# Four moved or thinned pieces of work in an eight-core, four-layer model kernel

### What is the reference?

```python
# layer 0 attention: a recurrence with one decay per head and state, 16 heads of 64
h = alpha * h + k[:, None] * v[None, :];  o = q @ h;  y = (o * silu(xn @ Wg.T + bg)) @ WO.T + bO
# layer 0 FFN: a shared and 8 routed experts, hidden width 1024, top 2
total = silu(x @ w1_shared) @ w2_shared + sum(cw[:, e] * (silu(x @ w1[e]) @ w2[e]) for e in range(8))
# layer 1 FFN: 16 experts, hidden width 256, top 4 in the best 2 of 4 groups
y += ((silu(x @ W1[e].T + b1[e]) * (x @ W3[e].T + b3[e])) @ W2[e].T + b2[e]) * we
# layer 2 FFN: 32 experts, hidden width 128, top 6
out += we * ((silu(x @ Wg[e].T) * (x @ Wu[e].T)) @ Wd[e].T)
# layer 3 attention: a selective state space block, 512 channels, 16 states
delta = softplus(u @ W_delta + b_delta)
h = exp(delta * A) * h + delta * B * u;  y = sum(h * C, over states) + u * D_param
y = (y * silu(res)) @ W_out
```

### What was edited?

- In a0 the eight weight pieces of f0's first unit and four of its second, which ACT and DVE split in spare time of head pairs 3 to 7, become four pieces of the first unit, one in each of pairs 4 to 7. The other eight are split in f0, during its first unit.
- In f0 the scale of unit 0 comes in unit 2 at its third group; it was in unit 3. The others stay.
- In f1 and f2 the tail units have one dummy matmul each at first (4 units and 7 units) and then none (4 and 7); all had two. The transposition of the routing weights (`turn_at`) comes one group later in f1 and one unit later in f2.
- In a3 PE makes three, then a fourth step's inputs ahead of the first spread of C; C is spread two ahead of the loop where it was four, and in the loop inputs come before a spread. VectorE makes the second `du3`, at step 4; it was GpSimd. ACT's copies of C, the second softplus and the second turned copy move by a step or so to match.

```diff
-        A0_SPARE = [[], [], [], [("up", 0, 0)], [("up", 0, 1), ("up", 0, 2)], [("up", 0, 3), ("dn", 0, 0)],
-                    [("dn", 0, 1), ("dn", 0, 2), ("dn", 0, 3), ("up", 1, 0), ("up", 1, 1)], [("up", 1, 2), ("up", 1, 3)]]
...
-                for kind, u, g in A0_SPARE[n]:
-                    (f0.high_up if kind == "up" else f0.high_dn)(act, u, g)
+                if n >= 4:
+                    f0.high_up(act, 0, n - 4)
...
-                for kind, u, g in A0_SPARE[n]:
-                    (f0.low_up if kind == "up" else f0.low_dn)(dve, u, g)
+                if n >= 4:
+                    f0.low_up(dve, 0, n - 4)
...
-                return {"f1": (3, 0), "f2": (4, 0)}[self.p]
+                return {"f1": (3, 1), "f2": (5, 0)}[self.p]
...
-                                keep_clock(pe, 2, bank=0)
+                                keep_clock(pe, 1 if s < f.units + f.lag - f.lead + 2 else 0, bank=0)
...
-                        if f.split and 0 < u and u + 1 < f.units:
+                        if f.split and u + 1 < f.units:
                             self.high_up(act, u + 1, g)
-                        if f.split and u:
+                        if f.split:
                             self.high_dn(act, u, g)
...
-                        if f.split and 0 < u and u + 1 < f.units:
+                        if f.split and u + 1 < f.units:
                             self.low_up(dve, u + 1, g)
...
-                        if f.split and u:
+                        if f.split:
                             self.low_dn(dve, u, g)
...
-                        if g == 1 and u == 3:
-                            scale(0)
-                        if g == 1 and u >= 3:
+                        if f.split:
+                            if u >= 2 and g == (2 if u == 2 else 1):
+                                scale(u - 2)
+                        elif g == 1 and u >= 3:
+                            if u == 3:
+                                scale(0)
                             scale(u - 2)
...
-            inputs(0)
-            inputs(1)
+            for q in range(3):
+                inputs(q)
             rows_of_c()
-            for q in range(BC_AHEAD):
-                if q >= 2:
-                    inputs(q)
-                spread_c(q)
-                if q == 1:
-                    delta(1)
+            inputs(3)
+            for j in range(C_AHEAD):
+                spread_c(j)
+            delta(1)
             for q in range(STEPS + SUM_LAG - 1):
-                if q < PAIRS - BC_AHEAD:
-                    spread_c(q + BC_AHEAD)
-                if q % PAIRS == 3 and q < STEPS - PAIRS:
+                if q % PAIRS == (4 if q < PAIRS else 3) and q < STEPS - PAIRS:
                     turn_du(q // PAIRS + 1)
+                if q + BC_AHEAD < STEPS:
+                    inputs(q + BC_AHEAD)
+                if q < PAIRS - C_AHEAD:
+                    spread_c(q + C_AHEAD)
                 if q in (PAIRS - 3, 2 * PAIRS - 3):
                     delta(q // PAIRS + 2)
-                if q + BC_AHEAD < STEPS:
-                    inputs(q + BC_AHEAD)
...
-            C_WITH = {2: [0], 3: [1], 4: [2, 3], 5: [4], 6: [5], 7: [6, 7]}
+            C_WITH = {3: [0], 4: [1], 5: [2, 3], 6: [4, 5], 7: [6, 7]}
...
+                    if q == 4:
+                        dve.wait_ge(sem("a3_delta"), 2)
+                        dve.tensor_tensor(du3[:, 1, :], d3[:, 1, :], u3[:, 1, :], ALU.mult).then_inc(sem("a3_du"), 1)
...
-                if ct + 1 < KT and j == (3 if ct == 0 else 2):
+                if 0 < ct < KT - 1 and j == 2:
                     pool.wait_ge(sem("a3_delta"), ct + 2)
```

More of the change, by code:

```diff
@@ L1745, in build @@
         DA, HB = len(dA3), len(hb3)
-        BC_AHEAD, DG_LOW, SUM_LAG = 4, 2, 3
+        BC_AHEAD, C_AHEAD, DG_LOW, SUM_LAG = 4, 2, 2, 3
         state_bank = [4, 5, 6, 7]
@@ L1953, in a3_act @@
                     take_c(c)
-                if ct + 1 < KT and j == (3 if ct == 0 else 1):
+                if ct + 1 < KT and j == (4 if ct == 0 else 1):
                     softplus(ct + 1)
-                if ct + 1 < KT and j == PAIRS - 1:
+                if ct + 1 < KT and j == (6 if ct == 0 else 7):
                     take_turned(ct + 1)
@@ L2036, in a3_dve @@
                 if ct + 1 < KT:
-                    if j == (3 if ct == 0 else 2):
+                    if j == (4 if ct == 0 else 2):
                         softplus(ct + 1)
+                    if q == 4:
+                        dve.wait_ge(sem("a3_delta"), 2)
+                        dve.tensor_tensor(du3[:, 1, :], d3[:, 1, :], u3[:, 1, :], ALU.mult).then_inc(sem("a3_du"), 1)
                     if j == 6:
```

### What did one profiled run look like?

One profiled execution on the slowest core, in us unless ns is written; L12 is line 12 of the kernel. 1 busy time (PEld: TensorE's weight loads), 2 busy tenths in 40 slices (PEclk: granted clock), 3 DMA queues, 4 the chain that ended last, 5 costly groups with the idle time before them and its releaser, 6 DMA issues.

```text
span 636.9 us, 15917 instructions; the slowest of 8 cores (631.2 to 636.9 us)
## 1 busy us (share of the span) xinstructions
PE 598.5 (94%) x5389; PEld 556.4 (87%) x5389; DVE 411.0 (65%) x1009; ACT 309.3 (49%) x745; POOL 90.1 (14%) x120
## 2 busy tenths in 40 slices
PE   8799888999999999889999999999999999999997
PEld 7798787989999988789999865689999879989997
DVE  1677675788788467669988265479977358961101
ACT  2823332564464255547765134368654557713331
POOL 0122210002534000000000100000100056630100
PEclk9999898999999999999999999999999989999999
DMA  8723333393432025533853031028953100220960
GB/s 231 267 68 134 134 134 133 117 352 137 146 108 80 35 75 192 200 133 144 336 202 130 4 133 67 2 70 262 328 180 140 41 26 2 68 64 10 316 242 9
DMA packets 14284, 86.84 MB, mean 136 GB/s; under 512 B 1596, under 2 KB 2302, under 8 KB 6014
## 3 DMA queue, kind: packets, MB, share of 16 engines
q1 hardware_dynamic: 14206, 85.83, 38.6%
HBM read 85.62 MB, written 0.20 MB: 135 GB/s over the span
## 4 chain that ended last, share of the span: by engine, by line
PE 78%; DVE 8%; issue 7%; ACT 5%; DVEq 0%; POOL 0%; ACTq 0%; POOLq 0%
PE ps L275 33%; PE ps L189 5%; PE ps L755 5%; PE ps L1151 5%; PE ps L1839 4%; PE ps L416 3%; PE ps L1853 2%; PE ps L455 1%; PE ps L1504 1%; PE ps L1326 1%; PE ps L1302 1%; PE ps L1793 1%; PE ps L1292 1%; PE ps L1559 1%; PE ps L282 1%
## 5 line engine op out<-in xcount | busy, mean ns | idle before, releaser
L189 PE MATMUL ps<-mean_sb 128*128 128x128 f32 x448 | 64.4, 288 | 4.0 <-DVE HT L1429 1.6
L189 PEld LDWEIGHTS ps<-mean_sb 128*128 128x128 f32 x448 | 58.3, 201 | 7.3 <-issue 7.1
L2009 DVE TENSOR_TENSOR_SCAN hb<-dA,h,ps 128x256 f32<-128x256 f32 x64 | 42.6, 726 | 8.4 <-PE ps L1839 7.4
L1174 ACT ACTIVATE f0raw<-ps 128x516 f32<-128x516 f32 x36 | 21.8, 608 | 43.6 <-PE ps L275 43.4
L1255 POOL TENSOR_TENSOR HT<-HT,f0scaled 128x516 f32<-128x516 f32 x8 | 27.0, 3374 | 96.9 <-DVE f0scaled L1208 96.7
L1179 ACT ACTIVATE f3hid<-ps,vecs 128x130 f32<-128x130 f32 x64 | 20.1, 365 | 33.3 <-PE ps L755 33.3
L1839 PE MATMUL ps<-dg,dt 128*128 128x256 f32 x128 | 33.9, 391 | 0.0
L225 ACT ACTIVATE SQ<-XC 128x258 f32<-128x258 f32 (+1 forms) x17 | 7.1, 420 | 54.5 <-DVE XC L248 54.3
L1206 DVE SCALAR_TENSOR_TENSOR f3scaled<-ps,vecs,f3rows 128x130 f32<-128x130 f32 x16 | 4.9, 348 | 43.9 <-PE ps L1151 36.3
L755 PE MATMUL ps<-XN,ring 128*128 128x130 f32 x256 | 30.0, 275 | 0.7 <-DVE XN L240 0.7
L1151 PE MATMUL ps<-f3hid,ring 128*128 128x130 f32 x256 | 30.0, 274 | 0.0
(11 more groups left out here) (766 smaller groups left out, 2071.8 us busy)
## 6 DMA issues: line engine op xcount, KB each, us to landing
ring<-in_w_f_up SPq DMA_DIRECT2D x33, 1024.0 KB, 6.3
ring<-in_w_f_dn SPq DMA_DIRECT2D x25, 1024.0 KB, 7.8
ring<-in_w_a SPq DMA_DIRECT2D x8, 706.0 KB, 17.0
ring<-in_w_a SPq DMA_DIRECT2D x8, 577.5 KB, 4.3
f2rowsb<-f_rows SPq DMA_DIRECT2D x1, 2193.0 KB, 19.9
f2rowsa<-f_rows SPq DMA_DIRECT2D x1, 1548.0 KB, 12.7
f1rowsb<-f_rows SPq DMA_DIRECT2D x1, 1032.0 KB, 12.7
ring<-in_w_a SPq DMA_DIRECT2D x1, 1024.0 KB, 13.4
```

Source lines behind the costliest of these rows:

```text
L189: pe.matmul(ps[:, bank, 0:P], x, x, start=True, stop=True)
L1174: act.activation(self.raw[G % 3], self.bank_pair(G), ACT.Silu).then_inc(self.sem("sig"), 1)
L2009: ins = dve.tensor_tensor_scan(hb3[q % HB][:, i, :], dA3[q % DA][:, i, :], state_in(q)[:, i, :], h03[:, ct, n:n + 1], ALU.mult, ALU.add)
```

### What were the times without the change?

| what | value |
|---|---|
| time, median of 3 runs | 647.95 us (638.95 to 694.96) |
| the profiled execution | 638.47 us |
| its span on the slowest core | 636.9 us (cores: 631.2 to 636.9) |
| PE busy | 598.5 us, 94% |
| DVE busy | 411.0 us, 65% |
| ACT busy | 309.3 us, 49% |
| POOL busy | 90.1 us, 14% |
| granted PE clock, mean of each core | 0.989 to 0.997 |
| share of PE in the chain that ended last | 78% |

### What was predicted before the run?

TensorE was taken to bound the kernel, busy 94% of the span. Terms 2.4 + 3.9 + 3 + 2.1 + 2 + 0.5 = 13.9 us, 11 taken from the profiled 638.5 us, gave 628 us, range 619 to 640.

### Faster or slower?

Change in run time: -1.7%.

The kernel after takes 626.67 us (median of 4 runs, 626.3 to 627.8); the kernel before takes 643.45 us (median of 4 runs, 636.18 to 694.96). The ratio of undisturbed executions is 0.9825, 95% interval 0.9802 to 0.9848: 1.75% faster. Some executions, of before and of three experiments (`spare_old`, `c_copies`, `delta_first`), ran with a lower granted clock on one die or both; they are left out of the ratios, and that is why the medians with them differ more than the ratio says. The profiled executions are the fair pair: 638.47 and 626.3 us, spans 636.9 and 624.8 us.

What follows compares the result with a forecast made beforehand.

Steps and rivals of the forecast that it cites:

- 2.4 and 3.9 us: Tails of f1 and f2: gains counted for taking out 12 of 16 and 21 of 28 dummies.
- the term of 3 us: End of a0: with one weight piece left, TensorE's 1.7 us wait and part of the half clock behind it go.
- forecast as free: f0's first unit: the eight pieces come back where VectorE had slack, with no loss expected.
- the earlier scale: f0: it takes away TensorE's wait, counted as 2.1 us.
- The later transposition of the routing weights: f1 and f2: the later turn was counted as a gain of 0.5 us.
- The step that failed: a3: the scan idles 3.99 us for its inputs; half was counted as gain, 2 us.
- C and the GpSimd diagonals then limit: a3: the reason given for counting only half of the scan's idle 3.99 us, 2 us.
- the 2.9 us that had been held back from the sum: Whole kernel: part of the 13.9 us expected to be lost in waits that now show, leaving 11 us.
- What had been feared: Eight pieces delay f0's second unit and routing 5 us; thinner tails halve the clock in normalisations behind: about 641 us.

Runs made afterwards that it cites:

- spare_old: Kernel after with a0's twelve spare weight pieces back in pairs 3 to 7 and none in f0's first unit: 630.04 us, ratio to before 0.9867.
- c_copies: Kernel after with ScalarE's last three copies of C in a3 behind the decays of steps 7, 8 and 9: 626.71 us, ratio to before 0.9816.
- delta_first: Kernel after with ScalarE's last three C copies behind later decays and PE's delta product ahead of inputs and spread: undisturbed executions 625.31 and 627.14 us.

### Why was the prediction right, and which step of it was not?

The change made the kernel 1.75% faster: 626.67 us, against 638.5 us for the profiled execution before. 628 us had been forecast, with 13.9 us of terms of which 11 were counted. Cut at the same instruction of each block, the traces of the two slowest cores differ by 12.1 us.

The main cause is that TensorE bounds the kernel and the change takes 33 unread matmuls (dummies) from the tails of f1 and f2: 5.6 us, the largest part. With two dummies put back behind every tail unit, and nothing else, the kernel took 632.8 us, 6.1 us more; the block of f1 grew by 1.85 us and that of f2 by 3.75. Forecast had been 2.4 and 3.9 us, from 0.22 us for a dummy in the chain of waits, less what VectorE's 1.0 us a unit would hide in f2; that working gives 2.6 and 4.1, and no reason was given for the 0.2 us less in each. f2 came out close to it, and by its mechanism: 1.02 us for a unit with one dummy, 0.73 us for one without, 1.17 with two. f1 was 0.55 us too high: its first tail units with one dummy stand 1.94, 1.77 and 1.82 us apart, hardly less than with two (2.13, 1.88 and 1.86), as their outputs take 1.55 and 1.60 us where they took 1.43. TensorE waits a little for VectorE, whose three operations of 0.6 us a unit the sum had left out for f1.

The second largest part is at the end of a0 and in f0. Five weight pieces on VectorE stood ahead of the addition for which TensorE waited 1.7 us; taking four of them away had been given 3 us, for the wait and for clock lost behind it. With the five pieces back, the time from the mask to the next pair's first operation was 5.31 us and not 3.38, so the wait alone is worth 1.9 us. The clock is real too: with five pieces the slowest core had a granted clock of 0.78 from 90 to 99 us (in the kernel before and in that run alike), and with one piece 1.00. What it cost was not measured by itself. With the pieces back the kernel took 630.04 us, about 3 us more, so the term of 3 us is of the right size, but that difference also holds 1.6 us at a lower clock at the end of a1 on the slowest core, which may be chance. The eight pieces moved to f0's first unit, forecast as free, cost 0.5 us there (f0 113.5 us with them in a0, 114.0 with them in f0), and the earlier scale, forecast at 2.1 us from TensorE's wait, gave 2.3.

The later transposition of the routing weights had been put at 0.5 us, without a row behind it, and gave 2.0: with the dummies as before and the later turn, f1 took 83.53 us against 84.50 and f2 86.53 against 87.58. TensorE had waited 0.7 and 1.0 us in front of the transposition, and both waits are gone; the remaining 0.3 us are not traced.

The step that failed is a3. Half of the scan's idle 3.99 us was forecast as gain. With a3 alone put back as it was, the kernel took 624.55 us, so this part of the change costs 2.1 us, and 2.26 us by the block (75.50 against 73.24 us on every core). The idle time did go, but it was not at the limit. GpSimd makes the diagonals (the matrices of B by which TensorE makes a step's inputs) for steps 5 to 7 between its multiplications by C, and so starts them behind the first copy of C. They did not come sooner with the inputs: the first of them started 23.3 us behind the block's start, where it had been 22.6, as the first copy of C came later too. TensorE now reached the inputs of steps 6 and 7 early and stood in front of them for 0.3 and 0.8 us, and for 0.7 us more in front of step 8, for the turned copy (ScalarE's copy of the transposed delta times u); with a3 as before it waits for neither diagonals nor turned copy there. Queued behind these waits stood the spreads of C (the matmuls that bring C to all partitions) and the delta product (the matmul ahead of the next softplus), so the delta product started at 35.5 us and not 33.7. It held ScalarE's softplus, that held the decays (the factors of the scan) of step 10, and VectorE, scanning almost without a gap from there, carried 1.9 us to the end.

With GpSimd's diagonals made while it waited for C anyway, the block fell to 73.96 us and the kernel to 624.89 us. That gives back 1.54 of the 2.26 us. Of the other 0.7, half comes behind the last scan and has no cause that a run shows; the cause of the rest was not tested either. Putting ScalarE's last copies of C behind later decays, the first idea, changed nothing (75.51 us), and the delta product put ahead of the inputs, together with those later copies, left the block at 75.03 us, with the last copy now waiting 2.09 us for its spread, so it does not tell what the product's place alone is worth. It was also foreseen, in the prediction's words, that "C and the GpSimd diagonals then limit"; the error was to read a shared limit as half a gain, where it left none and the new order had a price.

a3 before to after shows +1.3 us and not +2.26, because five of eight cores of before stood at 74.19 us and three at 73.24, by a lower granted clock at the head of the block, which is told below.

That the total came so near is in part luck. The miss in a3, more than 4 us by its block, was covered by the 2.9 us that had been held back from the sum, by 1.5 us more from the transposition, and by 0.8 us ahead of a0 that no part of the change explains.

What had been feared did not happen: f0's second unit was not delayed by 5 us (the block fell by 1.8), and no normalisation behind a thinned tail lost its clock: a2, behind f1's tail, took 49.75 us against 49.74, and a3, behind f2's, took its least time of before, 73.24 us, on all eight cores once its own part of the change was undone.

Two rules of the Trainium skill bear on this. By its page "TensorE: Matmul & The Clock Gate", section "Architectural detail: the array is 16× 32×32, not 1× 128×128", ScalarE and VectorE are strictly first in, first out; the trace agrees: ScalarE waited 1.09 and 1.16 us for spreads with its last copies of C while the decays of step 8 stood behind them, and with those copies placed later step 8 started at 34.6 us and not at 37.3. By its page "Trainium Architecture — The Big Picture", section "The five engines, in one table", GpSimd is two times slower than VectorE on streaming elementwise work; here one diagonal of 128x256 took 0.61 us on GpSimd and 0.41 on VectorE (which read B from PSUM), so the direction agrees and the ratio is 1.5.

### What carries over to other kernels?

A matmul kept only to hold the clock costs up to its full time (0.22 us for each here) where TensorE is the engine that others wait for; look in the chain of waits whether it stands back to back with real work, take it out there, and check that the clock behind holds. Before counting it in full, see whether another engine then sets the pace of a unit. Before giving an idle stretch of another engine as gain, find the item that comes last for the steps behind it and ask whether its own start moves; if not, the work that used to fill the wait is now queued behind it, and the block can get longer. Where an engine waits for its first input anyway, put its independent work there: moving six operations of GpSimd into such a wait gave 1.5 us.

### What did the runs show of the hardware that was not expected?

TensorE stood still in the scores of head pair 5 for 0.8 to 1.8 us, waiting for nothing that the profile shows, on seven of eight cores in the profiled execution of before and on three of eight in that of after. In the six kernels with one part of the change altered it was four to six cores, so the mean of a0 over the cores moves with it by chance. This is the row of PE's timeline in the kernel after, core 0:

```profile
69.79 0.59 PE L413 MATMUL ps<-q,k 64*128 64x1 f32 x4 [1.66 <-issue]
```

Around its end the granted clock fell (0.85 over the stretch from 67.3 to 78.5 us on core 7 of before, 1.00 in the pairs around it), and four records of the outputs took 2.01 us in the chain, 1.06 in the other pairs, so that a core that met it took about 3 us more in a0: 81.8 to 83.5 us against 78.4 to 79.2 in the kernel after. On core 7 of before the stretch from 66 to 74 us has two packets of the DMA queue for instructions beside a weight load, but no run tests whether they are the cause. It moves the slowest core by as much as a whole part of this change and is left open. A second such place is the end of a1: neither of the two kernels compared here lost clock there, but in five of the six others one to four cores did (0.86 from 258 to 270 us on core 7 with the spare pieces back) and took 59.75 us for a1 where the others took 58.16.

In a3's head the granted clock of before differs between cores at the same work. The windows of 8 us from 14 us behind the cut, core 7 and core 2 (us, then busy time and count of PE, PEld, DVE, ACT, POOL, then the clock):

```profile
510.19:518.19 8.00, 6.89 (x38) 5.47 (x37) 5.51 (x15) 2.88 (x7) 3.47 (x6) 0.79 0.05 20
```

```profile
510.10:518.10 8.00, 6.47 (x45) 5.11 (x43) 5.51 (x15) 3.51 (x9) 3.58 (x7) 1.00 0.03 13
```

The core with 0.79 on average, so at 1.2 GHz for a part of the stretch and at 2.4 for the rest, took 0.95 us more for the block (74.19 against 73.24). With a3 as before but the rest of the change, all eight cores had 73.24 us. Why they kept the clock there wasn't tried, and it may be chance: with the diagonals ahead, one of the eight cores took 74.83 us where seven took 73.96, at a lower clock in the same place.
